# First attention: maxima of the seventh key tile laid by ScalarE, one tile of values placed before the section's last pair of maxima

**Profiler page.** How to read it: one execution, slowest core, us unless ns; L and a number is a source line. 1 busy time by engine, 2 the same in 40 slices (tenths; PEclk the granted TensorE clock), 3 DMA queues, 4 the chain that set the end, 5 groups by cost and what they waited for, 6 DMA issues and landing times. The chain is left out here.

```text
span 1498.3 us, 22308 instructions
## 1 busy us (share of the span) xinstructions
PE 1301.3 (87%) x8410; PEld 800.2 (53%) x8421; DVE 1008.0 (67%) x1794; ACT 784.7 (52%) x1019; POOL 718.5 (48%) x326
## 2 busy tenths in 40 slices
PE   5959999999999999999999999979999667679118
PEld 4735555555555555555555555537666545468018
DVE  6256677676677677677566666674687599466984
ACT  5225555555555555555455555546455545448753
POOL 3406767766766767767766667652100234101000
PEclk9979999999999999999999999999999789999559
DMA  5440000000000000000000000004000100000001
GB/s 209 178 131 1 16 17 1 16 17 1 16 16 1 16 16 1 16 16 1 16 16 1 16 16 1 1 25 165 1 1 1 35 1 2 1 0 0 0 0 57
DMA packets 38171, 39.15 MB, mean 26 GB/s; under 512 B 2606, under 2 KB 34714, under 8 KB 38068
## 3 DMA queue, kind: packets, MB, share of 16 engines
q1 hardware_dynamic: 38068, 37.75, 7.6%
HBM read 26.49 MB, written 11.12 MB: 25 GB/s over the span
## 5 line engine op out<-in xcount | busy, mean ns | idle before, releaser
L625 POOL TENSOR_TENSOR att_acc<-att_acc,att_probs 128x1024 f32<-128x1024 f32 (+1 forms) x224 | 541.1, 2415 | 80.5 <-ACT att_probs L681 46.0
L753 DVE TENSOR_REDUCE att_mx<-att_side 128x1 f32<-128x512 f32 x528 | 339.6, 685 | 57.2 <-PE att_side L871 50.8
L681 ACT ACTIVATE att_probs<-att_sc 128x1024 f32<-128x1024 f32 x256 | 262.2, 1025 | 117.5 <-PE att_sc L927 113.4
L939 PE MATMUL att_po<-att_probs,att_v 128*64 128x512 f32 (+1 forms) x1152 | 268.4, 601 | 0.0
L620 POOL TENSOR_TENSOR att_acc<-att_probs 128x1024 f32<-128x1024 f32 x32 | 76.4, 2388 | 216.8 <-ACT att_probs L681 216.8
L939 PEld LDWEIGHTS att_po<-att_probs,att_v 128*64 128x64 f32 (+1 forms) x1152 | 74.2, 136 | 134.9 <-issue 119.2
L871 PE MATMUL att_side<-att_kh,att_qh 64*128 64x512 f32 x528 | 126.5, 465 | 17.1 <-DVE att_mx L753 12.6
L779 DVE SCALAR_TENSOR_TENSOR res_x<-att_side,att_o_inv,res_x 128x256 f32<-128x256 f32 x264 | 115.6, 479 | 30.9 <-PE att_side L910 20.6
L927 PE MATMUL att_sc<-att_qh,att_kh 64*128 64x512 f32 (+1 forms) x576 | 128.2, 430 | 1.0 <-ACT att_probs L681 1.0
L927 PE MATMUL att_sc<-att_qh,att_kl 64*128 64x512 f32 (+1 forms) x576 | 117.8, 394 | 0.0
L927 PE MATMUL att_sc<-att_ql,att_kh 64*128 64x512 f32 (+1 forms) x576 | 116.6, 390 | 0.0
(11 more groups left out here) (325 smaller groups left out, 2605.9 us busy)
## 6 DMA issues: line engine op xcount, KB each, us to landing
v_scratch<-val_vs SPq DMA_DIRECT2D x16, 512.0 KB
att_v<-v_scratch SPq DMA_DIRECT2D x16, 512.0 KB
moe_raw<-w_upT SPq DMA_DIRECT2D x2, 1408.0 KB, 10.0
res_x<-x SPq DMA_DIRECT2D x4, 512.0 KB, 5.9
moe_raw<-w_downT SPq DMA_DIRECT2D x2, 1024.0 KB, 6.3
out<-res_x SPq DMA_DIRECT2D x4, 512.0 KB, 3.1
att_qm<-att_maxrow SPq DMA_DIRECT2D x66, 2.0 KB
wv_raw<-L_xattn_Wkv SPq DMA_DIRECT2D x1, 1024.0 KB
```

The source lines that it names most:

```text
L625: nc.gpsimd.tensor_tensor(a[0:rows, :, :], a[0:rows, :, :], slot[0:rows, :, :], ALU.add).then_inc(acc_done, 1)
L681: nc.scalar.activation(dst, src, ACT.Exp).then_inc(exp_done, 1)
L753: nc.vector.tensor_reduce(mx[:, 4 * head + tile, half:half + 1], bank[:, :], AX.X, ALU.max).then_inc(side_done, 1)
L939: last = pe.matmul(po[rows_of[h], :], v[j // 2][0:rows, t, rows_of[h]], pr[0:rows, h, :], start=(t == 0), stop=(t == NKT - 1), skip_group_ ...
```

**Starting point.**

| what | value |
|---|---|
| median of 3 runs | 1500.11 us (1498.15 to 1503.22) |
| the profiled execution: its time, its span | 1500.07 us, 1498.3 us |
| busy over the span: PE, DVE, ACT, POOL | 87%, 67%, 52%, 48% |
| stretch 300 to 900 us: PE, DVE, ACT, POOL busy | 585.14, 410.38, 327.90, 415.33 us of 600 |
| granted clock of TensorE in that stretch | 1.00 |
| laying by ScalarE, L689 | 96 times, mean 1022 ns |
| exponential by ScalarE, L681 | 256 times, mean 1025 ns |
| reduction of a `max` job by VectorE, L753 | 528 times, mean 685 ns |
| fourth product (maxima) on TensorE, L927 | 384 matmuls, mean 407 ns |
| matmuls with the values, L939 | 1152, mean 601 ns |

**Computes.**

```python
weight = einsum('bhld,bhnd->bhln', q * scale, k * scale)
weight = where(full_mask, weight, neg)
weight = softmax(weight, axis=-1)          # over 1024 + 77 keys
out = einsum('bhln,bhnd->bhld', weight, v)
out = out.transpose(0, 2, 1, 3).reshape(b, l, heads * dim_head)
return out @ Wout                          # added to x
```

**Patch.** Tile 6 joins the laid tiles: ScalarE copies the maxima into its bank after the exponential of tile 4, and ahead of that of tile 5; TensorE leaves out the fourth product for tile 6 and waits for that copy in place of the exponential of tile 4. In the second section, the values of tile 3 move from behind the last pair of `max` jobs to just ahead of it.

```diff
-LAY_AFTER = {3: (4, 5), 6: (8,)}
+LAY_AFTER = {3: (4, 5), 4: (6,), 6: (8,)}
...
-    second = [("inv", 0), ("cmax", 0), ("cmax", 1), s[4], *m[8:10], s[5], *m[10:12], *k[1], s[6], *m[12:14], s[7], *m[14:16], *v[3:7]]
+    second = [("inv", 0), ("cmax", 0), ("cmax", 1), s[4], *m[8:10], s[5], *m[10:12], *k[1], s[6], *m[12:14], s[7], v[3], *m[14:16], *v[4:7]]
```

**Outcome.** New time over old: 1.0060, so slower.

| kernel | median | range | ratio to before, 95% interval |
|---|---|---|---|
| before | 1500.45 us (6 runs) | 1498.15 to 1503.22 | |
| changed | 1509.28 us (6 runs) | 1507.21 to 1513.86 | 1.0060 (1.0047 to 1.0073) |

The changed kernel is slower by 0.6%, some 9 us. Its profiled execution took 1513.28 us (span 1511.5 us), 4 us above its median, so stretches of it are compared here, and not the spans.

What follows compares the result with a forecast made beforehand. The prediction took TensorE to bound the first attention. Even units at about 0 and odd units at about +0.5 us, 16 of each, gave roughly +7 us: 1506.5 us, between 1497 and 1512, with chance 0.59 for slower.

Steps and rivals of the forecast that it cites:

- What bounds: First attention: TensorE bounds, busy 585 of 600 us; in the second section it runs beside VectorE, 1.37 us per pair of maxima.
- The copy in odd units: Second section, odd units: ScalarE's added copy of about 1.02 us makes tile 7 start about 0.3 us later.
- The copy in even units: Second section, even units: the projection of keys covers the copy, so the dropped product's 0.23 us are kept.
- The moved values: Second section, all units: splitting the block of values costs 0.2 to 0.3 us a unit for entering and leaving together.
- strongest rival: All units: values fill TensorE's waits for VectorE, copy hidden; 0.15 to 0.23 us a unit gained, about 1494; faster: 0.13.
- entering the values: Second section: from last maxima to values takes 0.43 us, 0.2 more than the 0.23 step, so entry costs about 0.2 us.
- The sum: Even units about 0, odd units about +0.5 us; over 16 units of each roughly +7 us, near 1507.

**Why the prediction was right, and where its terms were off.**

The forecast was 1506.5 us (1497 to 1512), slower; the time was 1509.28 us against 1500.45 us before. The main cause is in the odd ones of the attention's 32 units, where no projection of keys stands between the maxima and the scores of key tile 6, as it does in even units: the copy that ScalarE now makes there keeps TensorE idle for 0.50 us before tile 6. Odd units grew from 25.98 to 26.52 us each; with the copy alone they grew by 0.39 us. In the trace the odd units together lost 8.2 us, and the even ones won 1.6 us.

- **What bounds.** The forecast said that TensorE bounds this attention, with VectorE close behind in the second section. In the main it held: TensorE was busy 585 of 600 us before, and what it had to wait for the copy made the odd units longer. In even units, VectorE took over the end of that section as soon as TensorE had a product less (the third point).
- **The copy in odd units, +0.3 us forecast.** The copy alone made them 0.39 us longer (25.98 to 26.37 us). The mechanism is the one foretold: tile 6 waits for the copy, tile 7 for the exponential behind it. A second copy made TensorE's wait 1.05 us longer in odd units and left even ones at 29.50 us. With the tile of values put between the maxima and tile 6 in odd units, nothing else altered in the changed kernel, these units came back to 25.95 us and the kernel to 1500.83 us (ratio to before 1.0001, 0.9988 to 1.0013).
- **The copy in even units, -0.23 us forecast.** The projection of keys did cover the copy, but the dropped product is won only if the values are moved as well. The copy alone gave 0.05 us (29.59 to 29.54 us). TensorE came to the last pair of maxima earlier and waited there for VectorE to free a bank: that start lay 0.51 us behind the last product of tile 7, against 0.33 us before. With the values moved already, the copy gave 0.26 us (29.74 to 29.48 us): they stand where that wait was.
- **The moved values, +0.2 to 0.3 us a unit forecast.** This term was too high. The sign held for the move alone: 0.15 us in even and 0.18 us in odd units, and the kernel took 1506.86 us (1.0038, 1.0024 to 1.0052). Added to the copy, the move cost 0.15 us in odd units (26.37 to 26.52 us) and won 0.06 us in even ones (29.54 to 29.48 us), as the forecast's strongest rival had it for all units: the values fill a wait for VectorE. The forecast's 0.2 us for entering the values is the 0.43 us from the last maxima to the values less the 0.23 us between products. A part of this goes with the maxima, which had been held up for a bank of VectorE: behind such a pair scores start 0.31 us later, too, and 0.23 us later behind one that was not held up. Straight from a product to the values it was 0.37 us. A single tile of values then takes 1.01 us to the next maxima, one of three in a row 0.91 us. The Trainium skill, "TensorEngine Tiling (Array Packing)", section Key Properties, says that changing the tiling mode drains TensorE. The trace agrees in kind: maxima and scores run on two halves of 64 rows, the values on 128 rows, and the step from a product of scores to the values is 0.37 us where it is 0.23 us from product to product.
- **The sum.** Forecast about 0 in even units and +0.5 us in odd ones, roughly +7 us; the forecast's own terms, over 16 units of each kind, make 7.5 to 10.7 us. Measured -0.11 and +0.54 us, +6.6 us between the first and the last unit. The last unit, an odd one, comes on top with about 0.5 us. That the sum fits so well is partly luck: the copy in odd units cost more than forecast, the values less.
- **What stays open.** The medians differ by 8.8 us, the units by about 7.1 us with the last one. The rest lies ahead of the first unit (1.9 us in the two traces) and behind the last. Of the one profiled execution's surplus, 3.6 us lie between the start of the experts' products and the transposes of the second attention (144.1 us, 140.5 before). The copy alone has 141.1 us there, as have the values alone and the kernel with the values between maxima and tile 6, so it belongs to that execution. Yet these three too are 1.4 to 2.1 us longer from the last unit's start to the end than the one trace of before (525.95 us). Of that at most 0.4 us is the last unit's own, and no run tells whether that trace or they are the exception.

**What to carry to other kernels.**

Work moved from the bounding engine to an idle one is free only if its result is ready when the bounding engine comes to need it. Look at the idle engine's next instructions at that very place, in each kind of iteration: its share of busy time (52% here) tells nothing of it. If it comes late, put independent work of the bounding engine right there; one tile of values of 0.9 us, moved there, took odd units from 26.52 back to 25.95 us. And a filler that changes how the array is split costs its own entry and exit, so it pays where there is a wait to fill, and not elsewhere.

**What the runs showed of the hardware.**

In this kernel an idle time of TensorE of little over 1.5 us could cost as much again in clock. With the copy made twice in a row, one odd unit had the granted clock at 1.00 before the wait, mean 0.53 over the 3.50 us behind it, which is almost all at the lower of its two levels (1.2 GHz in place of 2.4 GHz), and 0.99 later; products stood 0.43 us apart in place of 0.23 us. All 16 odd units had this wait, 1.55 to 1.57 us long. Behind ten of them the granted clock was 0.51 to 0.65 over the next 3.5 us, and these units were 1.5 us longer than the others; behind six it stayed at 1.00. It is one execution, and no run tells what sets the ten apart from the six. Over the units but the first the mean granted clock was 0.98, as ten such falls would make it (10 x 3.5 us at half the clock, in a stretch of 873 us). With the 0.50 us wait of the changed kernel it did not occur: granted clock 1.00 from 300 to 900 us. The Trainium skill, "TensorE: Matmul & The Clock Gate", section "HAM oscillation — how this bites in real kernels", describes waits between bursts of matmuls that leave the next burst at the lower clock. The waits there are for DMA, some 3 to 5 us each; the trace shows the same with a wait of 1.57 us for ScalarE, in the middle of a kernel that is otherwise at full clock.
